# A ScalarE copy in an expert block moves ahead of the y store and the row load

**Profiler page.** How to read it: one execution, slowest core, us unless ns; L and a number is a source line. 1 busy time by engine, 2 the same in 40 slices (tenths; PEclk the granted TensorE clock), 3 DMA queues, 4 the chain that set the end, 5 groups by cost and what they waited for, 6 DMA issues and landing times.

```text
span 447.7 us, 8184 instructions
## 1 busy us (share of the span) xinstructions
PE 390.6 (87%) x2272; PEld 334.7 (75%) x2272; DVE 322.1 (72%) x737; ACT 185.7 (41%) x332; POOL 269.0 (60%) x293
## 2 busy tenths in 40 slices
PE   0887998199999999999999974999888989999981
PEld 0776877089988888988988753788776878888870
DVE  3665879946978988898896987376554756777664
ACT  1574574145455365455545351362222223333320
POOL 3053689835538656755855861666887480377772
PEclk9988999689999999999999996899999999999996
DMA  8761447055666567477266657754564641233235
GB/s 247 259 229 53 141 130 258 33 160 158 208 177 183 190 201 239 145 214 257 98 204 240 266 191 222 280 193 152 215 229 170 245 169 59 84 96 96 68 117 178
DMA packets 44861, 78.94 MB, mean 176 GB/s; under 512 B 5278, under 2 KB 25186, under 8 KB 43796
## 3 DMA queue, kind: packets, MB, share of 16 engines
q1 hardware_dynamic: 32916, 64.87, 43.2%
q10 hardware_dynamic: 9280, 8.00, 5.6%
q0 software_dynamic: 2624, 5.56, 4.1%
HBM read 56.13 MB, written 22.29 MB: 175 GB/s over the span
## 4 chain that ended last, share of the span: by engine, by line
PE 44%; DVE 15%; DMA 14%; issue 9%; POOL 5%; ACT 4%; ACTq 3%; DVEq 2%; SPq 2%; POOLq 1%
PE ps L978 21%; PE ps L1279 9%; DMA expert_out<-ysum 6%; DVE acc L1391 5%; PE ps L1176 4%; DMA xblk<-expert_rows 2%; DMA first_row<-in_L_ffn_bv 2%; DMA wq_raw<-in_L_gnn_Wq 2%; PE ps L1124 2%; PE ps L1178 2%; DVEq L340 2%; DVE ps L1705 2%; POOL picked L704 1%; DMA picked<-expert_out,ypos_i 1%; POOL lo L597 1%
## 5 line engine op out<-in xcount | busy, mean ns | idle before, releaser
L597 POOL TENSOR_TENSOR lo<-raw,hi 128x512 fp32r<-128x512 f32 x60 | 76.0, 1297 | 59.0 <-DVE acc L1391 55.4
L1279 PE MATMUL ps<-weights,bT_hi 128*128 x232 | 72.4, 393 | 0.0
L978 PE MATMUL ps<-hi,w1T_lo 128*128 128x512 f32 x128 | 55.8, 436 | 17.1 <-DVE w1T_lo L1332 10.3
L978 PE MATMUL ps<-hi,w1T_hi 128*128 128x512 f32 x128 | 53.0, 414 | 0.0
L978 PE MATMUL ps<-lo,w1T_hi 128*128 128x512 f32 x128 | 52.6, 411 | 0.0
L1279 PE MATMUL ps<-weights,bT_lo 128*128 x116 | 48.8, 420 | 3.8 <-ACT silu L952 3.1
L1279 PEld LDWEIGHTS ps<-weights,bT_hi 128*128 128x128 f32 x232 | 43.8, 189 | 7.5
L1176 PE MATMUL ps<-v,pT_hi 128*128 128x256 f32 (+3 forms) x242 | 44.7, 286 | 0.0
L978 PEld LDWEIGHTS ps<-hi,w1T_lo 128*128 128x128 f32 x128 | 25.8, 202 | 23.0 <-DVE w1T_lo L1332 10.5
L1279 PE MATMUL ps<-weights,gT_hi 128*128 x232 | 42.9, 283 | 0.0
L1391 DVE SCALAR_TENSOR_TENSOR acc<-raw,b1T,acc 128x512 f32<-128x512 f32 x48 | 41.4, 862 | 1.5
(11 more groups left out here) (222 smaller groups left out, 994.5 us busy)
## 6 DMA issues: line engine op xcount, KB each, us to landing
raw<-in_L_ffn_wg SPq DMA_DIRECT2D x8, 1024.0 KB, 6.3
raw<-in_L_ffn_wv SPq DMA_DIRECT2D x8, 1024.0 KB, 6.5
products<-ring SPq DMA_DIRECT2D x28, 256.0 KB, 4.0
landed<-products SPq DMA_DIRECT2D x7, 1024.0 KB, 7.2
adj_sb<-in_adj SPq DMA_DIRECT2D x10, 677.0 KB
bias<-biases SPq DMA_DIRECT2D x8, 640.0 KB, 5.5
w1raw<-in_L_ffn_w SPq DMA_DIRECT2D x8, 512.0 KB, 5.1
landed<-in_L_ffn_w SPq DMA_DIRECT2D x8, 512.0 KB, 4.2
```

The lines of the kernel that those rows point to most:

```text
L597: G.tensor_tensor(lo[j % RAWS][:, k, :], raw[j % RAWS][:, k, :], r32(hi[j % HIS][:, k, :]), ALU.subtract).then_inc(m_lo, 1)
L978: last = nc.tensor.matmul(o, a, b, start=begins and n == 0, stop=ends and n == len(m) - 1)
L1279: last = nc.tensor.matmul(o, stationary[i][:, k, :], part(e, ats[j] + k * width, width), start=n == 0, stop=n == len(m) - 1)
```

**Old kernel.**

| what | us |
|---|---|
| median of 3 runs | 450.05 (449.73 to 450.64) |
| the profiled execution | 449.44 |
| its span | 447.7 |
| PE busy | 390.6 (87%) |
| DVE busy | 322.1 (72%) |
| POOL busy | 269.0 (60%) |
| ACT busy | 185.7 (41%) |

**Task.**

```python
scores = xf @ router_w + router_b
probs = softmax(scores)
topk_p, topk_i = top_k(probs, 2)
h = xf @ w1[e] + b1[e]                                   # 256 -> 512, per expert e
gated = silu(h @ wg[e] + bg[e]) * (h @ wv[e] + bv[e])    # 512 -> 512
y = gated @ w2[e] + b2[e]                                # 512 -> 256
out = sum over the two experts of y * gate
x = x + out
```

**Change tried.** In ACT's part of an expert step the copy to `gT_hi`, with its two waits, moves from behind the row load to just behind `silu`, ahead of the y store. The order of the other engines stays as it is.

```diff
@@ -950,6 +950,11 @@
                     if s >= 1:
                         act.wait_ge(gated_done, s)
                     nc.scalar.activation(silu[:, :], ps[:, BANK_G[s % 2], :], ACT.Silu).then_inc(silu_done, 1)
+                if 0 <= s - 1 < BLOCKS:
+                    act.wait_ge(gT_mm, s)
+                    if s >= 3:
+                        act.wait_ge(y_mm, s - 2)
+                    copy(gT[(s - 1) % 2][0][:, :, :], by_k(ps[:, BANK_GT[(s - 1) % 2], :], KH)).then_inc(gT_hi, 1)
                 if 0 <= s - 3 < BLOCKS:
                     b = s - 3
                     act.wait_ge(y_sum, b + 1)
@@ -958,11 +963,6 @@
                     act.dma_start(ys[span(b, P), :], ysum[:, b % 2, :]).then_inc(y_out, 16)
                 if s + 3 < BLOCKS:
                     load_rows(s + 3)
-                if 0 <= s - 1 < BLOCKS:
-                    act.wait_ge(gT_mm, s)
-                    if s >= 3:
-                        act.wait_ge(y_mm, s - 2)
-                    copy(gT[(s - 1) % 2][0][:, :, :], by_k(ps[:, BANK_GT[(s - 1) % 2], :], KH)).then_inc(gT_hi, 1)
                 if s == 1:
                     slot_hi(2)
                 if s == 2:
```

**Estimate beforehand.** PE was taken as the bound, busy 87%, with 8.97 us lost where gT_hi stood behind slow y stores. -8.97 + 1.3 (row loads) + 0.8 (y store) = -6.9 from 450.05 gives 443.1 us, range 441.5 to 447.0.

**Effect.** Run time went down by 1.4%.

The changed kernel takes **443.49 us** (median of 4 runs, 442.53 to 445.26) against 450.02 of the kernel before beside it: a ratio of 0.9858, 95% interval 0.982 to 0.9895. The forecast was 443.1, in a range of 441.5 to 447.0. Two repeats gave 443.85 (0.9871, 0.9839 to 0.9903) and 443.83 (0.9876, 0.983 to 0.9922).

The account below looks back on a forecast made before the run.

Parts of the forecast that it names:

- all of the 8.97 us that hang on `gT_hi` can go: Twelve expert steps: with gT_hi ahead of the store's wait, their whole excess over full steps goes, -8.97 us before other terms.
- rival 3: ACT's queue: the stall moves on in full to bT_hi and silu behind the y store; no change, chance 0.04.
- What the next parts took back: Crowded places of the expert stage: row loads issued later cost +1.3 us, between 0 and 5.4.
- rival 2: DVE: ysum waits for the store two blocks back, 4 x 0.6 = 2.4 us, so 445.5; chance 0.08.
- Rival 1: Four crowded places: each row load lands as much later as issued, 5.4 us of waits, so 447.3; chance 0.14.
- 2.8 us for the whole: Whole change: gain if the skill's issue-early rule holds and row loads cost their upper bound; forecast said 6.9.
- Rival 4: Crowded row loads take 8.8 us to land, 2.8 late in four places: 3.0 slower, 453.1; chance 0.04.
- The y store: End of the kernel: the store POOL's third gather waits for goes later and nothing covers it, +0.8 us.
- The start of the stage: Steps 1 and 2: the row load delays ACT's weight splits for POOL, but POOL's own work covers it: 0, at worst 0.6.

Follow-up runs that it names:

- e2: Kernel before with its order kept, y stores counting on two semaphores in turn, so none waits for the last one's landing: 444.6 us, ratio 0.9899.
- e3: Kernel before with the gT_hi copy moved ahead of the row load only, still behind the y store: 444.51 us, ratio 0.9888.
- e11: Changed kernel with row load ahead of gT_hi before step 16, the old order from there, and a third ysum buffer; a repeat: 440.41 us, ratio 0.9793.
- e6: Changed kernel with a third ysum buffer, so DVE waits for the store three blocks back: 444.16 us, ratio 0.9913.
- e10: Changed kernel with row load ahead of gT_hi before step 16, the old order from there, two ysum buffers; a repeat: 442.71 us, ratio 0.985.
- e12: The changed kernel run again without edit, beside three other versions on one chip: 443.83 us, ratio 0.9876.
- e4: Changed kernel with the old order (store, load, gT_hi) from step 16 on: 443.46 us, ratio 0.9868.
- e5: Changed kernel with the row load ahead of the y store (gT_hi, load, store): 444.87 us, ratio 0.99.
- e9: Changed kernel with a third ysum buffer and the old order (store, load, gT_hi) from step 16 on: 443.76 us, ratio 0.9865.

**Why the prediction was right.**

**The evacuation.** The step "all of the 8.97 us that hang on `gT_hi` can go" holds. e2 takes away the wait and keeps ACT's order, and the steps lose 8.1; e3 lets the copy pass half of what it stood behind, and the steps lose about half. The stall did not move on to `bT_hi` (rival 3): in the crowded stretch of the changed kernel PE waits for row loads alone, and in e11 ACT is held in the same way and PE has no gap.

**What the next parts took back.** The term was 1.3 us; the three profiles of the changed kernel have 59.97, 60.38 and 61.20 less 58.48, so 1.5, 1.9 and 2.7. The size was a little low, and the step behind it named only half of the cause. Two waits are left: the row load behind the y store, for which PE waits, and `ysum` behind a store that lands late. Taking the second away alone gains nothing (e6); it counts once the load goes first (e10). The 2.7 of the repeat e12 is no new wait either: the load of the same place took 7.70 us and not 6.72. The prediction gave the second a chance of 0.08 as rival 2, and wrote that more than 0.5 us of it in several steps would prove the forecast wrong. In the profile it was 1.3 and 1.4 us in two crowded steps, in the repeat e12 4.3 in three, and the time still held; PE never waited for `ysum` itself there. That bound was too strict.

**Rival 1, loads that land later as they are issued later.** The prediction took a landing that hangs on the end of SP's traffic, and the landings bear it out. In the first crowded place of the changed kernel the load goes 2.30 us behind the products (310.20 and 307.90) and lands 0.49 behind them (315.79 and 315.30); before, it went 1.27 behind them and landed 0.17 behind. In the other three places the load goes 2.11, 1.55 and 1.56 us behind, where it was 0.96 to 0.98, and lands 0.36 to 0.45 behind, where it was 0.22 to 0.29. So 0.6 to 1.1 us of delay at the issue, against the products, became 0.1 to 0.3 at the landing. The rule of the Trainium skill (DMA: Bandwidth & Descriptors, Rules for kernel authors: issue early and wait late, so that "the fixed setup cost overlaps") gave 2.8 us for the whole by the reading that was set against the row; measured were 6.5. In e11 issuing early does pay: the load of step 8, which goes ahead of SP's weights, lands in 3.3 us. Rival 4 needed a landing of 8.1 us; the longest pieces of the chain are 6.72 and 6.79, and 7.70 in the repeat e12.

**The y store.** Forecast +0.8, measured +0.82, back to -0.05 in e4 and +2.04 in e5, where the store goes later still.

**The start of the stage.** Forecast 0. From the first product to step 7 the changed kernel took 0.31 us less than before, so nothing was lost there.

**What was not forecast.** The last 0.85 us of the sum: from the start of the last gather to the end 12.34 and not 11.49. Part of it is the gather itself, below; the rest lies within what the runs scatter. It was covered by the -1.12 of the earlier start, which is scatter too. So the sum came out so close (-6.79 and -6.9) by luck, with two small errors that cancel; the steps and the y store came about as forecast.

**What to carry to other kernels.**

In these kernels a wait for a DMA in the queue of ACT, which also computes, held everything that stood behind it, so look what stands behind such a wait, and move that ahead or take the reason for the wait away (another counter, another buffer). When the first stall goes, two smaller ones can stand behind each other: here a further buffer alone and an earlier load alone gave nothing beyond the scatter, and both together some 3 us (443.46 in e4, 440.74 and 440.41). And for a small transfer in a crowd ask first whether it goes before the bulk or after it, and what lets the bulk go.

**What the runs showed of the hardware.**

A row load of 128 KB issued 0.21 us behind 640 KB took as long as they, 6.6 us (e9); one issued 2.4 us ahead of the weights took 3.3 (e11). Behind 1 MB of products, being issued 0.6 to 1.1 us sooner brought 0.1 to 0.3 against their landing.

Two waits on worked-out numbers in place of one wait cost POOL 0.2 us a gather (e2), 3.9 us in all.

POOL's last gather took 1.56 to 1.64 us in all five profiles in which `gT_hi` goes ahead of the store to the end, and 1.35 or 1.36 in the nine in which the store goes first in the late steps. Why is open; no run looked for it.
